# A polyphase 5x5 filter in fp32: three shifted copies of the image on 96 rows instead of 16 tiles of 32x32

### What is the reference?

```python
# layer 0
u = groupnorm over (C, H, W); qkv = w(1536x512) @ u + b        # 8 heads of 64 channels
y = softmax(q k^T / 8) v;  x = x + out_w @ y + out_b
# layer 1
qkv = _conv(x, w_qkv)                                          # 1x1, 512 -> 1536
agg = _conv(_conv(qkv, w_dw, groups=w_dw.shape[0], pad=2), w_pw, groups=GROUPS_PW)   # 5x5 depthwise, then 8 -> 8
qkv = jnp.concatenate([qkv, agg], axis=1)                      # reshaped to heads of 3 * DIM, DIM = 8
q, k = relu(qkv[:, :, :DIM]), relu(qkv[:, :, DIM:2 * DIM]);  v = qkv[:, :, 2 * DIM:]   # v padded with a row of ones
vk = jnp.einsum('bhdn,bhen->bhde', v, k)
out = jnp.einsum('bhde,bhen->bhdn', vk, q)
out = out[:, :, :-1] / (out[:, :, -1:] + EPS)
return x + _conv(out, w_proj)                                  # 1x1, 1024 -> 512
```

### Which lines change?

Each `PC` now works with 96 rows: three copies of the image in `im`, each shifted by one pixel, lie on rows 0, 32 and 64, so that the three horizontal steps are summed in one matmul. It has 3 vertical steps x 16 groups of channels, on four column tiles of 32 columns, 48 matmuls in place of 144. There is one `im` buffer instead of two; it is filled in four quarters, by three DMAs each, and each quarter is refilled when the `PC` before has finished with it. A `PC` uses one of the two `scores` buffers in turn, where it used both. The weights come by three DMAs; `mix` is written by one activation of 128x1024, and the way of the q blocks through HBM has another layout and fewer DMAs. The durations in the list of `layer1()` are changed too.

```diff
--- before.py
+++ after.py
@@ -53,6 +53,9 @@
 PIX = HPB * WPB
 REACH = 3
 GROUP_ROWS = DIM * PHASES
+ROWS_IM = REACH * GROUP_ROWS
+SPAN_IM = PIX - REACH + 1
+FOURS = HEADS_SET // QUADS
 QIMAGES = [n for n, (j, t) in enumerate(IMAGES) if t == 0]
 
 CONV_BLOCKS = [(j, t) for j in range(SETS) for t in (1, 2) if (j, t) not in IMAGES]
@@ -190,7 +193,7 @@
                     add(10 * place[1, j] - 2, ("PW", j, t, h), 4 * PASS, conv(e), *used("VK", 1, j))
     for n, (j, t) in enumerate(IMAGES):
         read = ("TC",) + IMAGES[n - 2] + (1,) if n >= 2 and IMAGES[n - 2][1] else None
-        add(10 * j + 1, ("PC", n), 4.3, ("IM", n), ("PC_READ", n - 1) if n else None, read)
+        add(10 * j + 1, ("PC", n), 5.4, ("IM", n), ("PC_READ", n - 2) if n >= 2 else None, ("PC", n - 1) if n else None, read)
     for n, (s, j) in enumerate(CHAIN):
 
         before = CHAIN[n - 1] if n else None
@@ -274,10 +277,10 @@
                     to_tap.pop(0)
             if to_read:
                 n = to_read[0]
-                made = [done.get(("P1",) + IMAGES[n] + (1,), never)] + ([done.get(("PC", n - 2), never)] if n >= 2 else [])
+                made = [done.get(("P1",) + IMAGES[n] + (1,), never) + 3.5] + ([done.get(("PC", n - 1), never)] if n else [])
                 if max(made) < never:
                     out.append(("IMR", n))
-                    done["IM", n] = max(made) + 10.0
+                    done["IM", n] = max(made) + 9.0
                     to_read.pop(0)
             if kind == "PC" and chosen[1] + 2 < len(IMAGES):
                 out.append(("WC", chosen[1] + 2))
@@ -304,8 +307,8 @@
 def build(nc, x, w0qk, w0v, w0out, w1, wproj, pw_kv, pw_q, dw_kv, dw_kvs, dw_q, gnw, gnb, qk_bias, v_bias, out_bias,
           identity, block_mask, head_mask, quad_mask, quad_identity, ones, out):
     image = nc.dram_tensor("image", (len(IMAGES), P, PHASES * PIX), F32, kind="Internal").ap()
-    fused = nc.dram_tensor("fused", (len(IMAGES), P, PHASES, REACH * REACH * GROUP_ROWS), F32, kind="Internal").ap()
-    mixed = nc.dram_tensor("mixed", (SETS, P, PHASES, BLOCKS), F32, kind="Internal").ap()
+    fused = nc.dram_tensor("fused", (len(IMAGES), P, PHASES, REACH, REACH * GROUP_ROWS), F32, kind="Internal").ap()
+    mixed = nc.dram_tensor("mixed", (SETS, FOURS, P, BLOCKS), F32, kind="Internal").ap()
     ctx = ExitStack()
     with ctx:
         def sb(name, shape, dt=F32):
@@ -374,9 +377,9 @@
         v_t = [sb(f"v_t{s}", [P, QB, P + 1]) for s in range(2)]
         acc = [sb(f"acc{i}", [P, H, W])[:] for i in range(2)]
         side = [sb(f"side{i}", [P, H, W])[:] for i in range(2)]
-        wc = [sb(f"wc{i}", [P, QUADS, REACH, REACH, GROUP_ROWS]) for i in range(2)]
-        im = [sb(f"im{i}", [P, QUADS, HPB, WPB])[:] for i in range(2)]
-        mix = [sb(f"mix{i}", [P, QUADS, BLOCKS]) for i in range(2)]
+        wc = [sb(f"wc{i}", [ROWS_IM, HEADS_SET, REACH, GROUP_ROWS]) for i in range(2)]
+        im = sb("im", [ROWS_IM, HEADS_SET, PIX])
+        mix = [sb(f"mix{i}", [P, L])[:] for i in range(2)]
         num_t = sb("num_t", [P, QB, P])
         q_agg = [sb(f"q_agg{j}", [P, L])[:] for j in range(SETS)]
         feat = [sb(f"feat{k}", [P, L])[:] for k in range(2 * SETS)]
@@ -395,7 +398,8 @@
         fused_out = [sem(f"fused_out{i}") for i in range(2)]
         image_out = [sem(f"image_out{i}") for i in range(2)]
         q_agg_in = [sem(f"q_agg_in{j}") for j in range(SETS)]
-        im_in, wc_in = [[sem(f"{name}_in{i}") for i in range(2)] for name in ("im", "wc")]
+        im_in = [sem(f"im_in{q}") for q in range(FOURS)]
+        wc_in = [sem(f"wc_in{i}") for i in range(2)]
         mixed_out = sem("mixed_out")
 
         product = sem("product")
@@ -458,7 +462,7 @@
 
             for n in range(len(IMAGES)):
                 sp.wait_ge(fused_made, n + 1)
-                sp.dma_start(fused[n], made_w[:, n % 2].rearrange("p f s a c m -> p f (s a c m)")).then_inc(fused_out[n % 2], 16)
+                sp.dma_start(fused[n], made_w[:, n % 2].rearrange("p f s a c m -> p f s (a c m)")).then_inc(fused_out[n % 2], 16)
 
             sp.wait_ge(product, products(("V", QB - 1)))
             sp.dma_start(w_small[:], w0out).then_inc(wout_in, 16)
@@ -482,10 +486,13 @@
                     n = step[1]
 
                     sp.wait_ge(image_out[n % 2], 16 * (n // 2 + 1))
-                    if n >= 2:
-                        sp.wait_ge(pc_done, n - 1)
-                    rows = image[n].rearrange("(c r d) (f i) -> (r d f) c i", r=QUADS, d=DIM, f=PHASES)
-                    sp.dma_start(im[n % 2].rearrange("p c a b -> p c (a b)"), rows).then_inc(im_in[n % 2], 16)
+                    rows = image[n].rearrange("(q c d) (f i) -> (d f) q c i", q=FOURS, d=DIM, f=PHASES)
+                    for q in range(FOURS):
+                        if n:
+                            sp.wait_ge(pc_done, FOURS * (n - 1) + q + 1)
+                        for sx in range(REACH):
+                            sp.dma_start(im[sx * GROUP_ROWS:(sx + 1) * GROUP_ROWS, q * QUADS:(q + 1) * QUADS, 0:SPAN_IM],
+                                         rows[:, q, :, sx:sx + SPAN_IM]).then_inc(im_in[q], 16)
                 elif step[0] == "WC":
                     n = step[1]
 
@@ -495,19 +502,19 @@
                         for which, count in copies(("P1", 0, 0, 0)):
                             sp.wait_ge(emptied[which], count)
                     if n >= 2:
-                        sp.wait_ge(pc_done, n - 1)
-                    rows = fused[OF_IMAGES.index(IMAGES[n])].rearrange("(c r d) f m -> (r d f) c m", r=QUADS, d=DIM)
-                    sp.dma_start(wc[n % 2][:].rearrange("p c s a m -> p c (s a m)"), rows).then_inc(wc_in[n % 2], 16)
+                        sp.wait_ge(pc_done, FOURS * (n - 1))
+                    rows = fused[OF_IMAGES.index(IMAGES[n])].rearrange("(g d) f s m -> (d f) s g m", d=DIM)
+                    for sx in range(REACH):
+                        sp.dma_start(wc[n % 2][sx * GROUP_ROWS:(sx + 1) * GROUP_ROWS].rearrange("p g a m -> p g (a m)"),
+                                     rows[:, sx]).then_inc(wc_in[n % 2], 16)
                 elif step[0] == "QB":
                     j = step[1]
 
                     sp.wait_ge(pc_read, QIMAGES[j] + 1)
-                    for c in range(QUADS):
-                        rows = slice(c * QUAD, (c + 1) * QUAD)
-                        sp.dma_start(mixed[j, rows].rearrange("(r o) f b -> (o f) r b", r=QUADS),
-                                     mix[QIMAGES[j] % 2][rows]).then_inc(mixed_out, 16)
-                    sp.wait_ge(mixed_out, 16 * QUADS * (j + 1))
-                    sp.dma_start(q_agg[j], mixed[j].rearrange("p f b -> p (f b)"))\
+                    sp.dma_start(mixed[j].rearrange("q p b -> p q b"),
+                                 mix[QIMAGES[j] % 2].rearrange("p (q b) -> p q b", b=BLOCKS)).then_inc(mixed_out, 16)
+                    sp.wait_ge(mixed_out, 16 * (j + 1))
+                    sp.dma_start(q_agg[j], mixed[j].rearrange("q p b -> (q p b)").rearrange("(p t) -> p t", p=P))\
                         .then_inc(q_agg_in[j], 16)
 
         @block.tensor
@@ -611,8 +618,8 @@
                     n = IMAGES.index((j, t))
                     pe.wait_ge(pc_read, n + 1)
                     for i in range(4):
-                        by_channel = b[:].rearrange("p (c r m) -> p c r m", c=QUADS, r=QUADS)
-                        last = transpose(by_channel[:, :, i, :], mix[n % 2][:, i, h * P:(h + 1) * P], ident[:])
+                        at = i * BLOCKS + h * P
+                        last = transpose(b[:, i * P:(i + 1) * P], mix[n % 2][:, at:at + P], ident[:])
                 elif kind == "VK":
                     _, s, j = step
                     if s == 0:
@@ -687,21 +694,20 @@
                     last.then_inc(scores_full, 1)
                 elif step[0] == "PC":
                     n = step[1]
-                    pe.wait_ge(im_in[n % 2], 16 * (n // 2 + 1))
-                    pe.wait_ge(wc_in[n % 2], 16 * (n // 2 + 1))
-                    if n:
-
-                        pe.wait_ge(pc_read, n)
-                    for m in range(REACH * REACH):
-                        sx, dy = divmod(m, REACH)
-                        for c in range(QUADS):
-                            for r in range(QUADS):
-                                rows = slice(r * QUAD, (r + 1) * QUAD)
-                                at = r % 2 * HALF
-                                last = mm(scores[r // 2][c * QUAD:(c + 1) * QUAD, at:at + BLOCKS],
-                                          wc[n % 2][rows, c, sx, dy, :], im[n % 2][rows, c, dy:dy + HB, sx:sx + WB],
-                                          start=(m == 0), stop=(m == REACH * REACH - 1))
-                    last.then_inc(pc_done, 1)
+                    pe.wait_ge(wc_in[n % 2], 16 * REACH * (n // 2 + 1))
+                    if n >= 2:
+
+                        pe.wait_ge(pc_read, n - 1)
```

(20 more changed lines are left out.)

### Where does the old version spend its time?

One profiled execution on the slowest core, in us unless ns is written; L12 is line 12 of the kernel. 1 busy time (PEld: TensorE's weight loads), 2 busy tenths in 40 slices (PEclk: granted clock), 3 DMA queues, 4 the chain that ended last, 5 costly groups with the idle time before them and its releaser, 6 DMA issues.

```text
span 578.2 us, 10776 instructions; the slowest of 8 cores (573.3 to 578.2 us)
## 1 busy us (share of the span) xinstructions
PE 542.7 (94%) x4676; PEld 341.0 (59%) x4676; DVE 363.5 (63%) x498; ACT 213.5 (37%) x379; POOL 34.7 (6%) x39
## 2 busy tenths in 40 slices
PE   0799999999999999999999989988999999999997
PEld 0344566666667666787554456455666574666553
DVE  3471477667766776676431198992420899879756
ACT  0220455555566666566221243212333423121000
POOL 0457200100000002000000000000000000000000
PEclk9999999999999999999999999998999999999999
DMA  8694500000000000000002044445122512220003
GB/s 236 162 337 198 191 1 1 37 1 1 0 1 1 1 1 1 1 0 1 2 0 83 11 138 160 139 144 161 44 92 72 192 44 87 101 75 1 0 1 145
DMA packets 21406, 41.41 MB, mean 72 GB/s; under 512 B 4464, under 2 KB 15216, under 8 KB 20976
## 3 DMA queue, kind: packets, MB, share of 16 engines
q1 hardware_dynamic: 20208, 38.63, 21.1%
q10 hardware_dynamic: 1152, 2.10, 1.0%
HBM read 26.50 MB, written 14.22 MB: 70 GB/s over the span
## 4 chain that ended last, share of the span: by engine, by line
PE 90%; DVE 5%; issue 2%; DMA 2%; ACT 1%; SPq 0%; POOL 0%; DVEq 0%
PE bank L588 14%; PE bank L539 10%; PE bank L560 10%; PE scores L684 10%; PE bank L658 9%; PE scores L701 9%; PE bank L549 9%; PE bank L577 5%; PE bank L530 5%; PE bank L627 3%; PE bank L640 2%; DMA u<-in_x 2%; PE bank L597 1%; PE bank L646 1%; PE bank L566 1%
## 5 line engine op out<-in xcount | busy, mean ns | idle before, releaser
L980 DVE TENSOR_REDUCE neg_max<-scores 128x1 f32<-128x1024 f32 x64 | 78.2, 1224 | 42.4 <-PE scores L684 40.7
L588 PE MATMUL bank<-x,w_sb 128*128 128x512 f32 x192 | 85.9, 595 | 0.5 <-DVE x L1009 0.5
L709 ACT ACTIVATE probs<-scores,neg_max 128x1024 f32<-128x1024 f32 x64 | 71.4, 1115 | 38.6 <-DVE neg_max L980 36.8
L684 PE MATMUL scores<-k_st,q_st 128*128 128x512 f32 x256 | 80.0, 435 | 0.6 <-ACT probs L709 0.6
L1040 DVE SCALAR_TENSOR_TENSOR acc<-pad,dw_kv_sb,acc 128x1024 f32<-128x1024 f32 x48 | 61.4, 1279 | 28.2 <-ACT acc L709 28.2
L549 PE MATMUL bank<-ident,probs 128*128 128x128 f32 x512 | 66.3, 272 | 0.5 <-DVE k_st L965 0.5
L549 PEld LDWEIGHTS bank<-ident,probs 128*128 128x128 f32 x512 | 59.2, 141 | 7.6 <-DVE k_st L965 0.7
L539 PE MATMUL bank<-u,wqk_sb 128*128 128x512 f32 x128 | 59.9, 616 | 3.4 <-ACT u L709 3.4
L560 PE MATMUL bank<-pt,vy 128*64 128x256 f32 x512 | 58.8, 382 | 0.6 <-DVE pt L985 0.6
L701 PE MATMUL scores<-im,wc 32*32 32x256 f32 x2304 | 50.5, 384 | 9.0 <-issue 9.0
L588 PEld LDWEIGHTS bank<-x,w_sb 128*128 128x128 f32 x192 | 35.5, 192 | 39.2 <-issue 38.8
(11 more groups left out here) (80 smaller groups left out, 477.6 us busy)
## 6 DMA issues: line engine op xcount, KB each, us to landing
image<-img SPq DMA_DIRECT2D x8, 648.0 KB, 3.0
im<-image SPq DMA_DIRECT2D x8, 648.0 KB, 4.3
fused<-made_w SPq DMA_DIRECT2D x8, 576.0 KB, 3.5
wc<-fused SPq DMA_DIRECT2D x8, 576.0 KB, 4.4
w_sb<-in_w SPq DMA_DIRECT2D x4, 768.0 KB, 5.2
u<-in_x SPq DMA_DIRECT2D x4, 512.0 KB, 7.2
wqk_sb<-in_w0qk SPq DMA_DIRECT2D x4, 512.0 KB, 9.0
x<-in_x SPq DMA_DIRECT2D x1, 2048.0 KB, 10.1
```

What stands on the lines that cost most here:

```text
L588: last = mm(b[:], w1_sb[:, k, t, :], x1[:, k, h * HALF:(h + 1) * HALF], start=(k == 0), stop=(k == CB - 1))
L684: last = mm(scores[hd][:, h * HALF:(h + 1) * HALF], q_st[:, j % 2, hd, qb * P:(qb + 1) * P], k_st[:, j % 2, hd, part, h * HALF:(h + 1) * H ...
L709: return nc.scalar.activation(dst, src, func, **kw)
L980: v.tensor_reduce(neg_max[:, n % 4:n % 4 + 1], scores[n % 2][:], AX_X, ALU.max, negate=True)\
```

### How long did it take before?

| | |
|---|---|
| time, median of 3 runs | 580.52 us (579.99 to 581.24) |
| the profiled execution | 579.99 us |
| its span on core 0, the slowest | 578.2 us (other cores 573.3 to 577.0) |
| granted TensorE clock | 0.996 |
| PE (matmul) | busy 542.7 us, 94% |
| PEld (weight load) | busy 341.0 us, 59% |
| DVE (VectorE) | busy 363.5 us, 63% |
| ACT (ScalarE) | busy 213.5 us, 37% |

### Faster or slower?

The edit cost 1.5% of the run time.

The changed kernel takes 588.68 us (median; 588.11 to 590.29) beside 580.25 us for the kernel before on the same chip: a ratio of 1.015, 95% interval 1.0123 to 1.0178. It is slower by 8.4 us, where 570 us was forecast. A time is the median of all executions of a kernel, while a ratio, with its 95% interval, leaves out those in which the cores of one die were slowed at a lower clock.

The account below looks back on a forecast made before the run. Layer 1 was taken as bound by TensorE around the change: 15 us saved on eight filter steps, less 4 us for image waits, net about 11 us faster. Forecast 570 us, between 564 and 579, with chance 0.86 for faster.

Parts of the forecast that it names:

- The filter stage on four column tiles: Layer 1 filter steps (PC): 96 records at 56 ns, 5.4 us each instead of 7.3, about 15 us saved over eight.
- the gaps in issue: TensorE's issue time in layer 1 filter steps, 1.35 and 3.69 us in two shown; should mostly go with two thirds of instructions.
- the engine ran out of instructions: Prediction's reading of the 1.35 and 3.69 us of issue time in two filter steps, each 288 records plus weight loads.
- The way in which the time was to end on the other side: Rival: four column tiles reading the same rows stream at 83 ns a record, 8.0 us per PC; 590 us; slower had 0.11.
- The wait for the image: Layer 1 filter steps wait for threefold image reads, 12 DMAs from one queue into one buffer; charged 4 us.
- every saving lies on the path: Layer 1: TensorE hardly waits between groups, so all 15 us saved on the eight filter steps shorten the time.

### Why was the prediction wrong?

**The filter stage on four column tiles: right.** The forecast was 5.4 us for each of the eight filter steps (`PC`), without the gaps in issue, in place of 7.3 us. Measured: 5.32 to 5.36 us undisturbed. In all, the stage went from 50.5 us busy and 9.0 us idle with nothing to wait for to 43.5 us busy and 2.2 us idle: 13.8 us less. The gaps went with the number of records, as forecast; that the engine ran out of instructions in them, as the prediction read it, no run shows. Four column tiles of 32 do share the array. 96 records of 256 columns took 5.32 us, 55 ns each, where two tiles of 64 in layer 0 took 3.60 us for 32 records, 113 ns each. The Trainium skill, TensorEngine Tiling (Array Packing), "Available Configurations", lists 128x32 as four tiles; the trace agrees, with 96 of the 128 rows in use. The way in which the time was to end on the other side, that four tiles stream no faster than the 16 small ones did, did not happen. That the measured 588.68 us lies near the 590 us forecast for that way is chance: the cause is another one.

**The wait for the image: right in kind, too large in size.** 4 us were charged, 2.1 us were measured on the slowest core and at most 2.0 us on the others.

**What the prediction left out: the load of the projection weights.** It had TensorE go from one group to the next almost without waiting, so that every saving lies on the path, and of the new order it priced only the wait for the image, 4 us; the wait for weights it put at nothing, without a reason. This is the step that failed: that wait was 21.6 us, with 5.5 us more for slow records behind it. Layer 1 has one buffer for the projection weights of a set (768 KB), so that the next set can be fetched only when the last projection of this one is done. Before, a filter step and some small ones stood behind that projection, some 10 us of work, and the load landed in 4.1 to 5.6 us; TensorE never waited for it. The change undid this in three ways:

- The order. The host function that orders the groups knows nothing of the load. With the image counted as ready later, it put the next projection ahead of the filter step. The old filter with the new order alone took 584.99 us, 1.0078 times the kernel before, and waited 5.7 to 8.9 us for weights, about a third of the wait of the changed kernel.
- The traffic. The image is read three times over: HBM reads went from 26.50 to 37.02 MB. The load of the weights shares the DMA engines with it and takes 7.9 to 8.4 us to land. In the same order, and issued at the same point, right at the end of the projection, the two loads took 5.7 and 6.9 us beside the old image reads and 10.4 and 11.5 us beside the threefold ones, and the waits, as a mean over the cores, were 6.5 us and 16.2 us.
- The issue. The weights go out behind twelve image reads, which hold SyncE's queue for 6.4 us in place of 0.4. With the weights issued by ScalarE at once, the kernel took 585.11 us in place of 588.68, no more of a gain since they then took 10.4 to 11.5 us to land; the mean wait over the cores went from 20.2 to 16.2 us. So of the two it is mainly the traffic.

Together they make two waits of 10.4 and 11.2 us, 21.6 us on the slowest core. Behind each the clock was at half: eight records of the projection took 6.26 and 6.09 us in place of 3.43 us, 5.5 us more in all.

**The main cause, shown.** With two buffers for the projection weights, and order, image traffic and filter of the changed kernel kept, the time is 564.43 us, 0.9722 times the kernel before (0.9694 to 0.975). So the exposed load of the projection weights, with the clock it costs, is what turned a gain of about 16 us into a loss of 8 us; 27.1 us of wait and slow records were read from the trace, and 24.3 us came back. (Of the rest, 1.8 us are waits for VectorE's `num_t` that this kernel has and the changed one has not.)

**The sum in the trace.** On the slowest cores, -13.8 us for the filter, +21.6 us of waits and +5.5 us of slow projections give +13.3 us, and the span grew by 8.1 us. Of the other 5.2 us, 4.5 us can be pointed to. TensorE's first wait, in layer 0, was 12.4 us in place of 13.7; waits for VectorE's `num_t` fell from 1.7 to 0.2 us; a gap in issue of 0.5 us was gone; and the kernel before had a dip of the clock of its own behind its gap of 3.69 us (transposes of 1.71 us for 0.87, a projection of 3.80 us for 3.44).

**Order or data path?** Neither alone. The new filter in TensorE's old order took 584.74 us, ratio 1.0032 (0.9989 to 1.0076): the wait for the weights fell to 2.5 us, but the filter now waited 10.5 us for its image on the slowest core, and the clock fell there too. In the profiled execution its fastest core, with 5.0 us of waits for the image and 0.3 us for weights, had a span of 567.7 us beside 582.2 us.

**What stays open.** Whether it is the bytes of the image reads or their smaller packets (18,224 packets under 512 B beside 4,464 before) that slow the weights down was not tried.

### What carries over to other kernels?

Before pricing a faster stage, list what its time was covering: a load into a single buffer is hidden only as long as the work behind it stays both long enough and in its place. An order that is drawn up from durations must have every load in it, since a new number for one stage moves the others around a load that the list does not know. Where a change multiplies the bytes or the issues of one stream, look at what else stands in that queue and on those engines; for a load of known data the cure is to fetch it one step ahead, worth 24.3 us here.

### What did the runs show of the hardware?

- A wait of TensorE mostly cost more time behind it. Each of the six waits for weights of 3.97 to 11.2 us on the slowest cores left the eight records behind it at 5.10 to 6.53 us in place of 3.43, 1.7 to 3.1 us more; one of 1.80 us in a filter step that was waiting on and off left 48 records at 5.16 us in place of 2.7. But one of 2.47 us left its eight records at 3.67 us, with a granted clock of 1.00. The windows show a granted clock of 0.50, 1.2 GHz, around the long waits. The Trainium skill, TensorE: Matmul & The Clock Gate, "What's actually happening", has these same two states, idle at 1.2 GHz and busy at 2.4 GHz; the granted clock agrees.
- Sixteen tiles of 32x32 fell short of sixteen-fold sharing. Eight projection records of 512 columns took 3.43 us, so by an estimate a record of 256 columns takes 214 ns alone, 13 ns if sixteen share the array and 54 ns if four do. One filter step had 288 records in 6.0 us, 21 ns each, on top of gaps in issue of up to 3.7 us; the same sums in a third as many records, on four tiles with 96 of 128 rows filled, took 5.3 us, 55 ns each, without gaps. Fewer and larger records were faster though each tile had to stream more of them (24 in place of 18).
- A DMA issue on SyncE's queue took 0.37 us alone, and 0.43 us as a rule in a row of twelve, with single ones of up to 1.63 us (medians and maximum of the image reads, before and after).
